# A two-layer graph kernel on eight cores: the order of the calls on four engines chosen anew

## The chip, the cores and the metric

One Trainium2 chip, all 8 of its cores. Each core takes one batch element; nothing is exchanged between cores, and one launch computes all. The metric is the time on the device in microseconds (us), that of the slowest core. Engines: PE (TensorE), DVE (VectorE), ACT (ScalarE), POOL (GpSimd), SP (SyncE, whose queue issues the DMAs).

## The reference

Two graph layers over 1024 nodes with 256 features, each with a residual and a layer norm. Cut to what matters:

```python
# x: 8 x 1024 x 256, adj: 8 x 1024 x 1024, kernel: 256 x 256, W: 256 x 512, all float32
t0  = relu((adj @ x) @ kernel) * (row of x is not all zero)
x1  = layernorm(x + t0)
agg = (adj @ x1) / maximum(rowsum(adj), 1e-6)
out = layernorm(x1 + relu(concat([x1, agg], axis=2) @ W.T))
```

## The kernel before

The 1024 nodes are 8 rows of 128. Layer 0 first projects, y = x @ kernel, and then aggregates, adj @ y; layer 1 projects x1 by both halves of W at once (u for the node itself, z for its neighbours) and then aggregates adj @ z. Products of float32 are made of float16 parts on TensorE: each operand is scaled by a power of two and split into a high and a low part, and three of the four products are summed in one PSUM bank (high by high, high by low, low by high). Only the first row of layer 0 (`aggregate_plain`, L292) is done in float32, as its scale isn't known yet, and so is the projection y.

Every engine has one list of calls, written out by hand; an engine works through its list in order, and each call begins with the semaphores that it waits for. A call that waits holds up everything behind it on its engine. Nothing else orders the work. Buffers have fixed places.

What the steps do, by engine:

- PE: after 17 warm-up matmuls (L413) come `top_across` (L397) and `top_everywhere` (L402), which spread the largest magnitude of the kernel matrix over the partitions; `project_y` (L235, float32) for the first half of the nodes and `project_y_heads` / `project_y_rests` (L245, L257) for the second; `transpose_x` (L370); `sum_x` (L275) for the scale of y; `sum_rows` (L265) for the mask; `sum_magnitudes(c)` (L282), one column that gives the scale of row c of adj (or of W, c = T). Then layer 0 row by row: `high_y_high`, `high_y_low`, `low_y_high` (L303, L323, L329), each over blocks first to end; at most three rows are open at once, as there are three banks. Layer 1: `project_uz_high(i)` and `project_uz_low(i)` (L378, L390) need the transposed x1 of row i and, for the low one, `w_low`; `aggregate1(i, first, end)` (L338) does the three matmuls of each block, and needs `z_low` of that block and `adj_low(i)`; the last row is split by columns in three (L360).
- ACT: `abs_adj(i)` (L554) reads a row of adj for its magnitude; `w_high` (L591), `x1_high` (L604), `root` (L595), `take_z`, `take_u` (L614, L618), and `transpose_first` (L608), which issues the DMA that transposes x1 of row 0. The other seven transposes are on SP's queue (L173); each waits for `x1_low`, the first of them also for the one of ACT.
- POOL: `adj_high(i)` (L201) and `norm0(i)` (L205).
- DVE: `set_scale(c)` (L704), `adj_low(i)` (L720), `w_low` (L726), `add_x`, `sums`, `variance`, `inverse_root` and `negate_mean` for the layer norms, `keep_degree` (L775), `x1_low` (L781), `z_low` (L785), and at the end `divide`, `residual`, `norm1`.

The chain of a row of layer 0 is: `abs_adj` (ACT), `sum_magnitudes` (PE), `set_scale` (DVE), `adj_high` (POOL), `adj_low` (DVE), the three products (PE), `add_x`, `sums`, `variance` (DVE), `root` (ACT), `inverse_root` (DVE), `norm0` (POOL), `x1_high` (ACT), `x1_low` (DVE), a transpose (DMA), `project_uz` (PE), `take_z` (ACT), `z_low` (DVE), `aggregate1` (PE).

Of the kernel before, what the change touches and what calls it, by code (L numbers as in the profile page):

```python
# [7 lines left out]
def graph_layers(nc: bass.Bass, adjt: bass.AP, x: bass.AP, xt: bass.AP, k0: bass.AP, w1: bass.AP, out: bass.AP):  # L8
# [7 lines left out]
    T = adjt.shape[0]  # L16
# [26 lines left out]
    OF_W, COLUMNS = T, T + 1  # L43

    ctx = ExitStack()
    with ctx:
# [137 lines left out]
        def _(pool):  # L184
# [49 lines left out]
        def _(pe):  # L234
# [212 lines left out]
            sum_magnitudes(2)  # L447
            high_y_high(1, 2, 8)
            high_y_low(1, 0, 4)
            sum_magnitudes(3)  # L450
            high_y_low(1, 4, 8)
            low_y_high(1, 0, 4)
            high_y_high(2, 0, 4)
            low_y_high(1, 4, 6)
            sum_magnitudes(T)
            low_y_high(1, 6, 8)
            high_y_high(3, 0, 4)
# [24 lines left out]
            low_y_high(5, 0, 4)  # L482
            aggregate1(2, 0, 1)
# [609 lines left out]
```

## Time and profile before

| what | value |
|---|---|
| median of 2 runs | 75.44 us (75.31 to 75.57) |
| the profiled execution | 75.41 us; span of its slowest core, 3, 73.6 us |
| spans of the eight cores | 72.8 to 73.6 us |
| busy: PE, PE's weight loads, DVE, ACT, POOL | 67.3, 53.1, 52.0, 35.0, 17.9 us |
| moved by DMA | 9.27 MB, mean 126 GB/s |
| chain that ended last, shares of the span | PE 62%, DVE 24%, DMA 5%, issue 5% |

The span is counted from a core's first to its last instruction; some 1.8 us lie outside it. Matmuls are pipelined: the duration of one in the profile reaches into the next ones, so what a run of them costs is read from start to start. The slices of the page divide the span of 73.6 us by 40, which is 1.84 us each.

### The profile page before, as it was taken

The numbers are of one execution on the slowest core, as the hardware profiler recorded it, in microseconds if no ns is written. First come the engines' busy times: TensorE is split into PE (matmuls) and PEld (weight loads), VectorE is DVE, ScalarE is ACT, GpSimd is POOL, SyncE is SP. The second block draws the span as 40 slices with busy tenths as digits, with TensorE's granted clock in tenths as the row PEclk, the third lists the DMA queues.
The fourth block names the chain that finished last, engine by engine and source line by source line (L and its number), as shares of the span: only waits on it lengthen the run. The fifth ranks groups of instructions, "written<-read, shape, count | busy, mean of one in ns | idle before, by whom it ended". The sixth has DMA issues, their size and how long they took to land.

```text
span 73.6 us, 1597 instructions; the slowest of 8 cores (72.8 to 73.6 us)
## 1 busy us (share of the span) xinstructions
PE 67.3 (91%) x566; PEld 53.1 (72%) x566; DVE 52.0 (71%) x175; ACT 35.0 (48%) x83; POOL 17.9 (24%) x34
## 2 busy tenths in 40 slices
PE   4979999999999999997999999999999999999500
PEld 3748799987888886854787666758658888889500
DVE  0063347599899969999799779744013989999960
ACT  5261847579979189970847224528033021131110
POOL 5100330060929077429411440230000000000000
PEclk9999999999999999999999999999999999999995
DMA  0996999999999970300033023003300000008412
GB/s 0 256 198 192 265 318 321 327 352 318 312 345 325 295 108 0 72 12 0 0 71 71 12 60 71 0 9 71 71 0 0 0 9 0 0 0 269 163 50 92
DMA packets 7095, 9.27 MB, mean 126 GB/s; under 512 B 4656, under 2 KB 4912, under 8 KB 6960
## 3 DMA queue, kind: packets, MB, share of 16 engines
q1 hardware_dynamic: 6544, 9.05, 42.4%
q10 hardware_dynamic: 544, 0.13, 1.7%
q8 instruction: 4, 0.07, 0.4%
q14 instruction: 3, 0.02, 0.2%
HBM read 7.08 MB, written 1.05 MB: 110 GB/s over the span
## 4 chain that ended last, share of the span: by engine, by line
PE 62%; DVE 24%; DMA 5%; issue 5%; ACT 1%; DVEq 0%
PE agg_ps L327 7%; PE agg_ps L333 7%; PE agg_ps L321 7%; PE uz_ps L240 6%; PE agg_ps L299 5%; DMA k_in<-k 5%; DVE pre L825 4%; PE uz_ps L394 4%; PE uz_ps L388 4%; PE uz_ps L387 4%; DVE stats L745 3%; DVE res L773 3%; DVE pre L830 2%; DVE pre L736 2%; PE tr_ps L354 2%
## 5 line engine op out<-in xcount | busy, mean ns | idle before, releaser
L203 POOL TENSOR_SCALAR adj_h<-adj_in,scale 128x1024 f16<-128x1024 f32 x8 | 10.0, 1250 | 10.2 <-DVE scale L707 10.1
L601 ACT ACTIVATE std<-moments,eps 128x1 f32<-128x1 f32 x16 | 4.6, 292 | 14.4 <-DVE moments L750 14.3
L723 DVE SCALAR_TENSOR_TENSOR adj_l<-adj_in,scale,adj_h 128x1024 f16<-128x1024 f32 x8 | 10.1, 1268 | 0.0
L558 ACT ACTIVATE adj_l<-adj_in 128x1025 bf16<-128x1025 f32 x8 | 8.4, 1051 | 1.9 <-issue 1.8
L208 POOL TENSOR_SCALAR x<-pre,less_mean,rstd 128x256 f32<-128x256 f32 x8 | 5.4, 681 | 13.7 <-DVE less_mean L754 7.9
L333 PE MATMUL agg_ps<-y_h,adj_l 128*128 128x257 f16 x56 | 8.1, 273 | 0.5 <-DVE adj_l L723 0.5
L321 PE MATMUL agg_ps<-y_h,adj_h 128*128 128x257 f16 x56 | 7.8, 273 | 0.0
L327 PE MATMUL agg_ps<-y_l,adj_h 128*128 128x256 f16 x56 | 7.8, 271 | 0.0
L787 DVE SCALAR_TENSOR_TENSOR z_l<-uz_ps,z_h 128x256 f16<-128x256 f32 x8 | 3.4, 421 | 5.6 <-ACT z_h L616 5.6
L333 PEld LDWEIGHTS agg_ps<-y_h,adj_l 128*128 128x128 f16 x56 | 5.2, 98 | 1.8 <-DVE adj_l L723 0.9
L354 PE MATMUL agg_ps<-z_h,adj_h 128*128 128x256 f16 x24 | 6.5, 273 | 0.0
L356 PE MATMUL agg_ps<-z_h,adj_l 128*128 128x256 f16 x24 | 6.5, 273 | 0.0
L355 PE MATMUL agg_ps<-z_l,adj_h 128*128 128x256 f16 x24 | 6.5, 272 | 0.0
L321 PEld LDWEIGHTS agg_ps<-y_h,adj_h 128*128 128x128 f16 x56 | 5.3, 98 | 1.6
L606 ACT ACTIVATE x_parts<-x 128x256 f16<-128x256 f32 x8 | 3.3, 410 | 6.7 <-POOL x L208 6.7
L745 DVE BATCH_NORM_STATS2 stats<-pre 128x6 f32<-128x256 f32 x15 | 6.3, 420 | 0.1
L388 PE MATMUL uz_ps<-w_h,x1t 128*128 128x512 f16 x16 | 6.1, 379 | 0.0
L387 PE MATMUL uz_ps<-w_h,x1t 128*128 128x512 f16 x16 | 6.1, 378 | 0.0
L327 PEld LDWEIGHTS agg_ps<-y_l,adj_h 128*128 128x128 f16 x56 | 5.2, 97 | 0.7
L783 DVE TENSOR_TENSOR x_parts<-x,x_parts 128x256 f16<-128x256 f32 x8 | 3.5, 436 | 1.8 <-ACT x_parts L606 1.7
L413 PE MATMUL agg_ps<-warm 128*128 128x256 f16 x17 | 3.8, 420 | 1.1 <-DVE warm L889 1.1
L240 PE MATMUL uz_ps<-k_in,xt_in 128*128 128x256 f32 x16 | 4.7, 430 | 0.0
(129 smaller groups left out, 161.1 us busy)
## 6 DMA issues: line engine op xcount, KB each, us to landing
adj_in<-adjt SPq DMA_DIRECT2D x8, 512.0 KB, 13.0
xt_in<-xt SPq DMA_DIRECT2D x4, 256.0 KB, 5.6
x_in<-x SPq DMA_DIRECT2D x1, 1024.0 KB, 16.6
w_in<-w SPq DMA_DIRECT2D x1, 512.0 KB, 12.9
out<-res SPq DMA_DIRECT2D x1, 512.0 KB, 3.5
k_in<-k SPq DMA_DIRECT2D x1, 256.0 KB, 3.6
out<-res SPq DMA_DIRECT2D x1, 256.0 KB, 2.6
out<-res SPq DMA_DIRECT2D x2, 128.0 KB, 2.0
```

The lines of the kernel that those rows point to most:

```text
L203: nc.gpsimd.tensor_scalar(adj_h[:, i], adj_in[:, i, 0:N], col(scale, i), 1.0, ALU.mult, ALU.mult).then_inc(adjh_ready, 1)
L240: last = nc.tensor.matmul(y_pair(p)[:, t], xt_in[:, p, k, t * P:(t + 1) * P], k_in[:, k], start=(k == 0), stop=(k == FT - 1))
L321: nc.tensor.matmul(agg_ps[i % 3][:, 0:F + 1], adj_block(adj_h, i, k), y_h[:, k, 0:F + 1], start=(k == 0), stop=False)
L327: nc.tensor.matmul(agg_ps[i % 3][:, 0:F], adj_block(adj_h, i, k), y_l[:, k], start=False, stop=False)
L333: last = nc.tensor.matmul(agg_ps[i % 3][:, 0:F + 1], adj_block(adj_l, i, k), y_h[:, k, 0:F + 1], start=False, stop=(k == T - 1))
L354: nc.tensor.matmul(bank[:, 0:F], adj_block(adj_h, i, k), z_h[:, k], start=(k == 0), stop=False)
L355: nc.tensor.matmul(bank[:, 0:F], adj_block(adj_h, i, k), z_l[:, k], start=False, stop=False)
L387: nc.tensor.matmul(uz_ps[i % 2][:], x1t[:, i, 0, k], w_h[:, k], start=(k == 0), stop=False)
L388: nc.tensor.matmul(uz_ps[i % 2][:], x1t[:, i, 1, k], w_h[:, k], start=False, stop=False)
L558: nc.scalar.activation(adj_l[:, i, 0:N + 1].bitcast(bf16), adj_in[:, i, 0:N + 1], ACT.Abs, accum_out=col(mag, i)).then_inc(mag_ready[i], 1)
L723: nc.vector.scalar_tensor_tensor(adj_l[:, i, 0:N], adj_in[:, i, 0:N], col(scale, i), adj_h[:, i], ALU.mult, ALU.subtract).then_inc(adjl_re ...
L745: nc.vector.bn_stats(stats[:, layer, i], pre1[:, i] if layer else pre0[:, i]).then_inc(stats_ready[layer], 1)
```

## The change

Only the lists of calls change: their order on PE, DVE, ACT and POOL, and the places at which PE's runs of blocks are divided. No operation, engine, buffer or wait inside a call is another. SP's list stays. The core of the diff (what is left out is of the same kind, and stands on PE between the parts shown, on ACT and DVE in the middle and on DVE in the last stage):

```diff
@@ -216,17 +216,17 @@
             adj_high(1)
             adj_high(2)
             adj_high(3)
+            adj_high(4)
             norm0(0)
-            adj_high(4)
-            norm0(1)
             adj_high(5)
             adj_high(6)
+            norm0(1)
+            norm0(2)
             adj_high(7)
-            norm0(2)
             norm0(3)
             norm0(4)
+            adj_high(0)
             norm0(5)
-            adj_high(0)
             norm0(6)
             norm0(7)
...
@@ -412,26 +412,26 @@
             for _ in range(WARM_UPS):
                 nc.tensor.matmul(agg_ps[2][:, 0:2 * P], warm[:, 0:P], warm[:], start=True, stop=True)
             top_across()
+            top_everywhere()
             project_y(0, 0)
-            transpose_x(0)
             project_y(0, 1)
-            top_everywhere()
             project_y(1, 0)
             project_y(1, 1)
+            transpose_x(0)
             project_y_heads(2, 0)
-            transpose_x(1)
+            project_y_rests(2, 0)
             sum_x(0)
             sum_x(1)
             sum_x(2)
             sum_x(3)
             end_sum_x()
-            project_y_rests(2, 0)
             project_y_heads(2, 1)
+            project_y_rests(2, 1)
             project_y_heads(3, 0)
             project_y_rests(3, 0)
             project_y_heads(3, 1)
-            project_y_rests(2, 1)
             project_y_rests(3, 1)
+            transpose_x(1)
...
             sum_rows(4)
             sum_rows(5)
             sum_rows(6)
-            aggregate_plain(0, 2)
+            sum_magnitudes(1)
             sum_rows(7)
-            sum_magnitudes(1)
-            aggregate_plain(2, 8)
+            aggregate_plain(0, 6)
...
-            high_y_high(2, 4, 8)
-            high_y_low(2, 0, 4)
             sum_magnitudes(4)
+            high_y_low(3, 0, 4)
             high_y_low(2, 4, 8)
-            high_y_high(3, 4, 8)
-            high_y_low(3, 0, 4)
-            low_y_high(2, 0, 8)
-            high_y_high(4, 0, 4)
             high_y_low(3, 4, 8)
-            high_y_high(4, 4, 8)
-            high_y_low(4, 0, 4)
-            low_y_high(3, 0, 4)
-            high_y_low(4, 4, 8)
+            low_y_high(2, 0, 4)
+            high_y_high(4, 0, 6)
+            low_y_high(2, 4, 6)
+            high_y_high(4, 6, 8)
+            high_y_low(4, 0, 2)
             sum_magnitudes(5)
+            low_y_high(3, 0, 2)
+            high_y_low(4, 2, 6)
+            low_y_high(2, 6, 8)
+            high_y_low(4, 6, 8)
+            low_y_high(3, 2, 4)
+            sum_magnitudes(6)
+            low_y_high(4, 0, 2)
             low_y_high(3, 4, 8)
-            low_y_high(4, 0, 8)
-            sum_magnitudes(6)
+            low_y_high(4, 2, 6)
+            high_y_high(5, 0, 6)
+            low_y_high(4, 6, 8)
+            high_y_high(5, 6, 8)
+            high_y_low(5, 0, 2)
+            high_y_high(6, 0, 2)
+            high_y_low(5, 2, 4)
+            high_y_high(6, 2, 6)
             project_uz_high(0)
-            high_y_high(5, 0, 8)
-            high_y_low(5, 0, 8)
             sum_magnitudes(7)
+            high_y_high(6, 6, 8)
+            high_y_low(6, 0, 2)
+            high_y_low(5, 4, 8)
+            low_y_high(5, 0, 8)
             project_uz_low(0)
-            high_y_high(6, 0, 4)
             project_uz_high(1)
-            low_y_high(5, 0, 4)
+            high_y_high(7, 0, 4)
+            project_uz_low(1)
+            high_y_high(7, 4, 6)
             aggregate1(2, 0, 1)
-            low_y_high(5, 4, 8)
-            project_uz_low(1)
-            high_y_high(7, 0, 4)
-            high_y_high(6, 4, 8)
-            high_y_high(7, 4, 8)
-            high_y_low(7, 0, 4)
-            high_y_low(6, 0, 4)
+            high_y_low(6, 2, 4)
+            sum_magnitudes(0)
+            high_y_low(6, 4, 6)
+            high_y_high(7, 6, 8)
+            high_y_low(6, 6, 8)
...
+            project_uz_high(7)
+            aggregate1(3, 2, 3)
+            project_uz_low(7)
+            aggregate1(0, 6, 7)
             aggregate1(4, 0, 1)
-            aggregate1(1, 1, 2)
-            aggregate1(3, 1, 2)
-            project_uz_high(4)
-            aggregate1(1, 2, 3)
-            project_uz_low(4)
-            aggregate1(3, 2, 3)
-            aggregate1(2, 2, 3)
-            aggregate1(0, 0, 2)
-            project_uz_high(5)
-            aggregate1(1, 3, 4)
-            project_uz_low(5)
-            aggregate1(2, 3, 5)
-            aggregate1(3, 3, 4)
-            aggregate1(0, 2, 3)
-            aggregate1(1, 4, 6)
-            aggregate1(3, 4, 5)
-            project_uz_high(6)
+            aggregate1(1, 5, 7)
+            aggregate1(0, 7, 8)
+            aggregate1(1, 7, 8)
+            aggregate1(2, 5, 6)
+            aggregate1(3, 3, 5)
+            aggregate1(2, 6, 7)
+            aggregate1(3, 5, 6)
+            aggregate1(2, 7, 8)
+            aggregate1(3, 6, 8)
             aggregate1(5, 0, 1)
-            project_uz_high(7)
-            project_uz_low(6)
-            project_uz_low(7)
-            aggregate1(0, 3, 7)
-            aggregate1(3, 5, 6)
-            aggregate1(0, 7, 8)
-            aggregate1(1, 6, 8)
-            aggregate1(4, 1, 2)
+            aggregate1(4, 1, 3)
+            aggregate1(6, 0, 1)
+            aggregate1(4, 3, 4)
             aggregate1(5, 1, 2)
-            aggregate1(2, 5, 7)
-            aggregate1(3, 6, 7)
-            aggregate1(2, 7, 8)
-            aggregate1(3, 7, 8)
-            aggregate1(5, 2, 3)
-            aggregate1(4, 2, 5)
-            aggregate1(5, 3, 4)
-            aggregate1(4, 5, 8)
+            aggregate1(4, 4, 8)
+            aggregate1(5, 2, 4)
+            aggregate1(6, 1, 2)
             aggregate1(5, 4, 8)
-            aggregate1(6, 0, 8)
+            aggregate1(6, 2, 8)
             aggregate1_last(0)
             aggregate1_last(1)
             aggregate1_last(2)
...
             x_scaled(1)
-            abs_adj(2)
-            abs_adj(3)
             relu_first()
             abs_w()
+            w_high()
+            abs_adj(4)
+            x_scaled(2)
             root(0, 0)
-            abs_adj(4)
-            w_high()
+            x_scaled(3)
+            abs_adj(5)
             x1_high(0)
+            abs_adj(6)
             root(0, 1)
-            x_scaled(2)
             transpose_first()
-            abs_adj(5)
-            x_scaled(3)
-            abs_adj(6)
+            root(0, 2)
             x1_high(1)
...
             top_of_k()
-            rest_of_k()
             top_of_tops()
             row_of_top()
             square_of_top()
             xt_split(0)
+            rest_of_k()
             xt_split(1)
             scale_of_y()
+            keep_y(2)
             keep_y(1)
+            keep_y(3)
+            set_scale(1)
             y_low(0)
-            keep_y(3)
...
-            keep_degree(2)
             adj_low(4)
             set_scale(5)
+            x1_low(0)
+            keep_degree(2)
             add_x(2)
-            epsilon(2)
+            set_scale(6)
             sums(0, 2)
+            inverse_root(0, 1)
+            variance(0, 2)
+            degrees(0)
+            negate_mean(0, 1)
+            keep_degree(3)
             add_x(3)
-            variance(0, 2)
-            set_scale(6)
+            sums(0, 3)
+            units(4)
+            variance(0, 3)
+            epsilon(4)
+            keep_degree(4)
+            negate_mean(0, 2)
             x1_low(1)
-            w_low()
-            keep_degree(3)
-            epsilon(3)
-            add_x(4)
-            sums(0, 3)
             inverse_root(0, 2)
-            negate_mean(0, 2)
-            variance(0, 3)
-            set_scale(7)
             adj_low(5)
             units(5)
+            units(6)
+            set_scale(7)
+            negate_mean(0, 3)
+            w_low()
+            inverse_root(0, 3)
+            add_x(4)
+            sums(0, 4)
+            x1_low(2)
             z_low(0)
-            degrees(0)
+            epsilon(5)
             invert_w()
...
             divide_part(0)
+            variance(1, 6)
             residual_part(0)
             divide_part(1)
             sums_part(0)
             residual_part(1)
             divide_part(2)
-            variance(1, 6)
+            sums_part(1)
             residual_part(2)
-            sums_part(1)
+            inverse_root(1, 6)
             sums_part(2)
-            inverse_root(1, 6)
             variance(1, 7)
```

## Rows read from the trace of the kernel before

**Rows 1.** Spans and granted clock of the cores: core 6.

```profile
core 6: 73.6 us, clock 0.983
```

**Rows 2.** The page, core 3, part 2: 40 slices, busy tenths, granted clock.

```profile
PE   4979999999999999997999999999999999999500
...
PEclk9999999999999999999999999999999999999995
DMA  0996999999999970300033023003300000008412
```

**Rows 3.** Timeline of PE, core 3: start, us, engine, line, [idle before <- releaser].

```profile
32.98 0.38 PE L388 MATMUL uz_ps<-w_h,x1t 128*128 128x512 f16 x1
33.81 0.62 PE L333 MATMUL agg_ps<-y_h,adj_l 128*128 128x257 f16 x4 [0.45 <-DVE adj_l L723]
```

**Rows 4.** Timeline, core 3, the end: PE's last block, DVE's last part.

```profile
68.95 0.19 PE L367 MATMUL agg_ps<-z_h,adj_l 128*128 128x64 f16 x1
...
69.26 0.28 DVE L835 SCALAR_TENSOR_TENSOR pre<-agg_ps,rdeg,u 128x64 f32<-128x64 f32 x1
```

**Rows 5.** Timeline, core 6, the start: PE and DVE.

```profile
1.06 3.81 PE L413 MATMUL agg_ps<-warm 128*128 128x256 f16 x17 [1.06 <-DVE warm L889]
...
4.60 0.69 DVE L853 TENSOR_REDUCE k_mag<-k_in 128x1 f32<-128x512 f32 x1 [3.60 <-DMA k_in<-k]
...
5.43 0.37 PE L400 MATMUL agg_ps<-ident,k_mag 128*1 128x128 f32 x1 [0.57 <-DVE k_mag L853]
...
5.60 1.35 PE L240 MATMUL uz_ps<-k_in,xt_in 128*128 128x256 f32 x4
...
5.87 0.27 DVE L861 TENSOR_REDUCE k_top<-agg_ps 1x1 f32<-1x128 f32 x1
...
6.18 0.27 DVE L866 TENSOR_SCALAR k_row<-ones_row,k_top 1x128 f32<-1x128 f32 x1
...
6.78 0.38 PE L375 MATMUL agg_ps<-ident,xt_in 128*128 128x128 f32 x2
...
7.96 0.48 PE L406 MATMUL agg_ps<-k_row,ones_row 1*128 1x128 f32 x2
...
8.38 2.00 PE L240 MATMUL uz_ps<-k_in,xt_in 128*128 128x256 f32 x8
```

**Rows 6.** Chain that ended last, core 3, merged pieces: start, us, what.

```profile
23.83 0.89 PE agg_ps L333 x8
...
42.13 0.22 PE uz_ps L387
```

**Rows 7.** Timeline, core 3: `w_high`; from a sum to its scale.

```profile
22.15 1.13 ACT L593 ACTIVATE w_h<-w_in,scale 128x1024 f16<-128x1024 f32 x1
...
27.21 0.17 PE L287 MATMUL sum_ps<-mag,down 128*128 128x1 bf16 x1
...
27.42 0.16 DVE L707 TENSOR_SCALAR scale<-sum_ps 128x1 uint32<-128x1 uint32 x1 [0.67 <-PE sum_ps L287]
```

**Rows 8.** The page, part 5, groups: busy us, mean ns | idle before, releaser.

```profile
L208 POOL TENSOR_SCALAR x<-pre,less_mean,rstd 128x256 f32<-128x256 f32 x8 | 5.4, 681 | 13.7 <-DVE less_mean L754 7.9
...
L606 ACT ACTIVATE x_parts<-x 128x256 f16<-128x256 f32 x8 | 3.3, 410 | 6.7 <-POOL x L208 6.7
```

**Rows 9.** Timeline, core 3: passes of DVE and POOL over 1024 columns that overlap.

```profile
29.09 1.22 POOL L203 TENSOR_SCALAR adj_h<-adj_in,scale 128x1024 f16<-128x1024 f32 x1 [0.30 <-DVE scale L707]
...
29.25 2.14 DVE L728 SCALAR_TENSOR_TENSOR w_l<-w_in,scale,w_h 128x1024 f16<-128x1024 f32 x1
...
32.47 1.28 DVE L723 SCALAR_TENSOR_TENSOR adj_l<-adj_in,scale,adj_h 128x1024 f16<-128x1024 f32 x1
...
32.65 2.08 POOL L203 TENSOR_SCALAR adj_h<-adj_in,scale 128x1024 f16<-128x1024 f32 x1 [2.34 <-DVE scale L707]
```

**Rows 10.** The tile `x1t`, its DMAs: first core 3, then core 0.

```profile
DMA to landing us min/median/max: 2.4/2.4/3.8
...
DMA to landing us min/median/max: 2.4/2.4/4.7
```

More of the change, by code:

```diff
@@ L452, in _ @@
-            low_y_high(1, 0, 4)
-            high_y_high(2, 0, 4)
+            high_y_high(1, 4, 8)
+            high_y_low(1, 0, 6)
+            high_y_high(2, 0, 6)
+            sum_magnitudes(T)
+            high_y_low(1, 6, 8)
+            low_y_high(1, 0, 2)
+            high_y_high(2, 6, 8)
+            high_y_low(2, 0, 2)
+            low_y_high(1, 2, 4)
+            high_y_high(3, 0, 2)
+            high_y_low(2, 2, 4)
+            high_y_high(3, 2, 6)
             low_y_high(1, 4, 6)
-            sum_magnitudes(T)
+            high_y_high(3, 6, 8)
@@ L490, in _ @@
-            high_y_low(6, 0, 4)
+            high_y_low(6, 2, 4)
[3 more added lines that the diff above has]
+            high_y_low(6, 6, 8)
+            project_uz_high(2)
+            low_y_high(6, 0, 2)
+            high_y_low(7, 0, 2)
+            low_y_high(6, 2, 6)
+            project_uz_low(2)
+            low_y_high(6, 6, 8)
+            high_y_low(7, 2, 4)
             aggregate1(1, 0, 1)
-            sum_magnitudes(0)
-            high_y_low(6, 4, 8)
@@ L494, in _ @@
-            low_y_high(6, 0, 4)
             high_y_low(7, 4, 8)
-            low_y_high(6, 4, 8)
-            project_uz_high(2)
-            project_uz_low(2)
+            low_y_high(7, 0, 2)
+            aggregate1(1, 1, 2)
+            low_y_high(7, 2, 8)
+            project_uz_high(3)
+            project_uz_low(3)
+            aggregate1(0, 0, 2)
             aggregate1(3, 0, 1)
-            low_y_high(7, 0, 4)
-            project_uz_high(3)
-            low_y_high(7, 4, 8)
             aggregate1(2, 1, 2)
-            project_uz_low(3)
@@ L537, in _ @@
-            aggregate1(5, 2, 3)
-            aggregate1(4, 2, 5)
-            aggregate1(5, 3, 4)
-            aggregate1(4, 5, 8)
+            project_uz_high(4)
+            project_uz_low(4)
+            aggregate1(1, 2, 3)
+            aggregate1(3, 1, 2)
+            aggregate1(0, 2, 3)
+            aggregate1(2, 2, 3)
+            aggregate1(0, 3, 4)
+            aggregate1(2, 3, 4)
+            aggregate1(1, 3, 4)
+            project_uz_high(5)
+            project_uz_low(5)
+            aggregate1(0, 4, 5)
@@ new lines, in _ @@
+            aggregate1(2, 4, 5)
+            project_uz_high(6)
+            project_uz_low(6)
+            aggregate1(1, 4, 5)
+            aggregate1(0, 5, 6)
+            project_uz_high(7)
+            aggregate1(3, 2, 3)
+            project_uz_low(7)
+            aggregate1(0, 6, 7)
+            aggregate1(4, 0, 1)
+            aggregate1(1, 5, 7)
[4 more added lines that the diff above has]
+            aggregate1(2, 6, 7)
@@ L694, in _ @@
             root(1, 3)
+            take_u(6)
+            take_u(7)
             root(1, 4)
-            take_u(7)
             root(1, 5)
@@ L910, in _ @@
+            units(2)
+            y_low(2)
+            set_scale(3)
+            add_x_first()
             y_low(3)
-            set_scale(3)
-            units(2)
-            add_x_first()
             sums(0, 0)
-            variance(0, 0)
+            set_scale(OF_W)
             keep_degree(0)
             adj_low(2)
+            epsilon(2)
+            units(3)
+            adj_low(3)
+            variance(0, 0)
+            set_scale(4)
+            keep_degree(1)
+            add_x(1)
@@ L918, in _ @@
+            epsilon(3)
+            sums(0, 1)
             negate_mean(0, 0)
-            set_scale(OF_W)
             inverse_root(0, 0)
-            add_x(1)
-            set_scale(4)
-            sums(0, 1)
-            epsilon(1)
-            keep_degree(1)
-            variance(0, 1)
-            units(3)
-            units(4)
-            x1_low(0)
-            adj_low(3)
-            negate_mean(0, 1)
-            inverse_root(0, 1)
-            keep_degree(2)
+            variance(0, 1)
@@ L970, in _ @@
-            negate_mean(0, 4)
-            x1_low(3)
-            epsilon(5)
-            set_scale(0)
-            z_low(1)
-            sums(0, 5)
+            x1_low(3)
+            inverse_root(0, 4)
+            set_scale(0)
+            sums(0, 5)
+            adj_low(7)
+            negate_mean(0, 4)
+            degrees(1)
+            units(7)
+            z_low(1)
+            keep_degree(5)
             variance(0, 5)
-            adj_low(7)
+            add_x(6)
+            sums(0, 6)
@@ L978, in _ @@
             x1_low(4)
-            keep_degree(6)
-            epsilon(6)
-            negate_mean(0, 5)
-            inverse_root(0, 5)
-            degrees(1)
-            add_x(6)
-            z_low(2)
-            x1_low(5)
-            sums(0, 6)
-            degrees(2)
-            variance(0, 6)
-            adj_low(0)
-            keep_degree(7)
-            degrees(3)
+            variance(0, 6)
+            negate_mean(0, 5)
+            epsilon(7)
+            degrees(2)
+            adj_low(0)
@@ L1005, in _ @@
             negate_mean(0, 7)
+            z_low(4)
             x1_low(7)
+            degrees(3)
+            degrees(4)
             z_low(5)
             z_low(6)
+            degrees(5)
             z_low(7)
```

110 lines of the change are left out of this document (49 added, 61 removed).

## The prediction

> **What bounds the kernel now.** I read the spans of the cores first: the time is that of the slowest core; the page is of core 3, with 73.6 us, and core 6 is as long [rows 1]. The profiled execution took 75.41 us, so 1.8 us lie around the span; the median of the runs shown is 75.44, and I make the sum against 75.41. Next the slices of the page: TensorE reads 9 from the fourth to the thirty-seventh save for one 7, the nineteenth, which is 33.1 to 35.0 us [rows 2]. No other engine is as full. Third, the timeline of TensorE on core 3. After its start it waits in one place worth naming, just there: the last pass of an L388 starts at 32.98 and lasts 0.22 to the next issue, and the next block, of L333, starts at 33.81, so 0.61 us are lost to `adj_low(5)` [rows 3]; I take the same for core 6, whose lists are the same. Last the end: TensorE issues its final block at 68.95, DVE takes up the last part at 69.26, and from there to 73.6 follow a few dependent DVE and ACT steps and the store [rows 4]. So the end is TensorE's end plus 4.3, and TensorE's end is its start, plus its work, plus its waits. The work is the same before and after: every call stays and no operand changes. A new order can win only those 0.61, something at the end, and whatever little gaps there are; it can lose wherever it makes TensorE wait.
>
> **The start.** `top_everywhere` moves from behind `project_y(0, 1)` to right behind `top_across`. It waits for `row_of_top`, which waits for `top_of_tops`, which waits for `top_across`; before, two projections covered that chain, now nothing stands between. I take core 6, the later of the two slowest [rows 5]. `top_across` starts at 5.43 and ends at 5.80; `top_of_tops` starts at 5.87, `row_of_top` at 6.18 and ends at 6.45. From a DVE end to a waiting TensorE start it is 0.14 (4.60 + 0.69 = 5.29 to 5.43). So L406 can start at 6.59. It holds the engine for 0.42 (7.96 to 8.38), and `project_y(0, 0)` starts at 7.01 where it started at 5.60. There it took 1.18 (to 6.78), since its first passes still ran at the lower clock level; at 0.24 a pass (8 in 2.00, less the drain of the last) it takes 0.96 and ends at 7.97, 1.19 later than before. The 0.42 of L406 no longer come later, so the net is **+0.77**. `rest_of_k` leaves its place ahead of `top_of_tops`, but that cannot start before `top_across` ends, which gives at most 0.07: lower bound 0.70. If the first projection still takes 1.18, it is 0.98. I take 0.77. Nothing in front of TensorE absorbs it: after the start it runs through, and what stands behind L406 on its queue is all the work of the kernel. `rest_of_k` itself is needed only by `project_y_heads(2, 0)`, behind four projections and a transpose (over 4 us), so that move costs nothing.
>
> **The early middle.** `set_scale(1)` goes ahead of the second `y_low`, `aggregate_plain` is no longer cut at 2, and the three-term blocks of rows 1 to 4 are cut in twos and sixes. A block costs 0.11 (eight in 0.89), a pass of L387 0.22 [rows 6]; cutting costs nothing, since weights are loaded for each block anyway. One wait is possible: on ACT `w_high` now stands ahead of `abs_adj(4)`. From `sum_magnitudes(T)` to `sum_magnitudes(4)` TensorE has 24 blocks, 2.67. The chain beside it is a hand-over of 0.21 to `set_scale(OF_W)` (27.21 to 27.42), about as much to ACT, 1.13 for `w_high`, at most as much for `abs_adj(4)`, and 0.1 back: 2.8 [rows 7]. Bounds 0 and 0.25; I take 0.05, as the pieces overlap at their ends.
>
> **The first rows of layer 1.** `w_low` moves behind `set_scale(7)`, close ahead of `project_uz_low(0)`, which needs it. From `sum_magnitudes(6)` to `project_uz_low(0)` TensorE has 46 blocks, 5.11, four passes of 0.22 and a small sum: 6.1. Beside it runs: `set_scale(6)` (an estimate of 0.3: the hand-over of 0.21 and the rest of `add_x(2)`, which stands ahead of it), a hand-over of 0.2, `adj_high(6)` 1.22, `norm0(1)` 0.68, `x1_high(1)` 0.41, `x1_low(1)` as long, 0.1, `adj_low(5)` 1.28, four small DVE steps, issued closer than the 0.16 of one [rows 7], estimated at 0.25, `w_low`, and 0.1 [rows 8, 9]. With `w_low` at 1.28, as the like-sized `adj_low(5)`, that is 6.2: a wait of **0.1**. Now rows 9: `w_low` took 2.14 when a POOL pass had begun 0.16 ahead of it, and the POOL pass took 2.08 when `adj_low(5)` had begun 0.18 ahead. The one that begins second waits for the other. After the change `norm0(2)` and `adj_high(7)` stand on POOL just when `w_low` is due; if `adj_high(7)` goes through first, `w_low` ends 1.2 later. Bounds 0 and 1.2. I take 0.1, since DVE issues `w_low` some 0.1 after `set_scale(7)` and POOL needs a hand-over of 0.2.
> [...]
>
> **The transposes.** `transpose_first` goes behind `abs_adj(6)` and `root(0, 1)` on ACT, which is later than before. `sum_magnitudes(6)` needs `abs_adj(6)` too, and from it TensorE has 30 blocks, 3.3, to `project_uz_high(0)`: the transpose is issued 3.1 to 3.8 ahead of its use, by whether ACT or TensorE is the later there. From issue to landing a transpose took 2.4 as a rule; the slowest, the first of its kernel, took 3.8 on core 3 and 4.7 on core 0 [rows 10], beside loads that are over by its new place (the DMA share falls at slice 15, 25.8 to 27.6 us, and stays low [rows 2]). Bounds 0 and 1.6. The next transpose, on SP's queue, waits for it and for `x1_low(1)`. I take 0.2 for both together, nearer to nothing, because of the empty queues.
>
> **The late middle and the end.** The runs of `aggregate1` come in another order, and the last `project_uz` rows fall among them. Each `z_low` and each `adj_low` that a run needs is due 0.1 to 3 us ahead by the same additions; I allow 0.05 (0 to 0.3). At the end 40 blocks of three matmuls each (`aggregate1`, by its calls) instead of 37 stand behind the end of row 0, so DVE may begin its last chain 1.0 us (3 x 3 x 0.11) earlier against TensorE's end. It wins little by this, as the last part waits for TensorE anyway [rows 4]; `variance(1, 6)` leaves the chain behind 69.26: **-0.1** (0 to -0.3).
>
> **Sum.** Start +0.77; waits in the middle 0.05 + 0.1 + 0.2 + 0.05 = 0.4 in place of 0.61, so -0.2; end -0.1. That is +0.47, and 75.41 becomes **75.9 us**.
>
> **The rivals.** *The port.* POOL's `adj_high(7)` gets ahead of `w_low`, and `project_uz_low(0)` waits 1.2 in place of 0.1: 77.0, slower than before by 2.1%. It decides as soon as the POOL pass begins ahead. For it speaks 2.14 at 29.25, against it 1.28 at 32.47 [rows 9].
> *The clock.* On core 6 the warm-up ran at the lower of the two levels, 1.2 GHz (17 matmuls of 256 columns in 3.81, 0.22 each, twice the 0.11 of later), and the rise to 2.4 GHz came inside `project_y(0, 0)` [rows 5]; the granted clock reads 9 in both, so the spacing alone tells them apart there. The new wait of 0.8 stands just ahead of that point. If the rise comes only after two more projections, they cost 0.96 more each: 77.8. Against it: after TensorE's end the granted clock still reads 9 in the slice from 69.9 to 71.8 [rows 2], and the wait of 0.57 ahead of `top_across` did not keep the level down.
> [...]
> *The transpose is late.* It lands after 4.7, and `project_uz_high(0)`, 3.45 behind its issue in the middle of the two, waits 1.25 in place of 0.2: 77.0. It decides from a landing time of 3.5 on. For it speaks core 0's 4.7 [rows 10], against it that the loads are over.
> *The waits of the middle vanish.* If all 0.61 go and nothing comes in their place, 75.41 + 0.77 - 0.61 - 0.1 = 75.4, even. For it speaks that `w_low`'s 2.14, which made `adj_low(5)` late, is out of its way.
>
> **How the numbers follow.** My forecast 0.52, the port 0.15, the clock 0.08, the late transpose 0.10, the even case 0.15. The range goes from 75.1 (the even case with the larger gain at the end) to 77.3 (port or transpose with their spread), which leaves out the clock and the outer tails. About 2% can be told from no change here, so 73.9 and 76.95 are the limits. Slower: the clock 0.08 and about half of the port and of the late transpose, 0.20 in all. Faster by 2% would need 1.5 us out of a TensorE that loses 0.61: 0.03. Within 2%: 0.77.
>
> **What would show it.** Right: TensorE idle for 0.7 to 1.0 between L400 and L406 on all cores, `row_of_top` as its releaser; `project_y(0, 0)` 1.3 to 1.4 later than before, relative to `top_across`; no wait over 0.3 between 20 and 56 us; the span of the slowest core near 74.1. The port would show as `w_low` over 2 us with a POOL pass ahead and a wait at L394; the clock as L240 passes of over 0.4 beyond 7 us; the transpose as a wait at L387. It would be wrong if TensorE did not stand still at L406, or if a wait that I called covered, such as one for `adj_low(0)` or a `z_low`, were longer than 0.5.

## The result and the profile after

The change makes the kernel **slower**: the median is 78.8 us (77.15 to 86.01) against 75.51 for the kernel before on the same chip, ratio 1.030 [1.022, 1.037]. The profiled execution took 78.59 us, with 76.8 us of span on its slowest core, again core 3. In some executions of this kernel and of its variants a part of the cores has a mean granted clock of 0.82 to 0.84, and the time is 85 to 86 us; the ratios leave out those and what lies over 1.5% above the fastest (the 1.030 rests on three executions, 77.15 to 78.24, while the eight below 80 us have a median of 78.6), except in e3 and e7 below, where every execution was at 86.

First the spans of the cores, which answer to [rows 1]:

```profile
core 0: 73.6 us, clock 0.990
core 1: 76.6 us, clock 0.986
core 2: 76.6 us, clock 0.984
core 3: 76.8 us, clock 0.985
core 4: 75.1 us, clock 0.980
core 5: 76.5 us, clock 0.985
core 6: 74.9 us, clock 0.977
core 7: 75.1 us, clock 1.000
```

Before, the eight were within 0.8 us; now there are three kinds, near 73.6, 75 and 76.7, though all run the same lists. The timeline of PE on core 3 at the start, beside [rows 5], shows where it splits (start, us, engine, line, [idle before <- releaser]):

```profile
3.59 1.27 PE L413 MATMUL agg_ps<-warm 128*128 128x256 f16 x5
5.45 0.37 PE L400 MATMUL agg_ps<-ident,k_mag 128*1 128x128 f32 x1 [0.58 <-DVE k_mag L876]
6.59 0.76 PE L406 MATMUL agg_ps<-k_row,ones_row 1*128 1x128 f32 x2 [0.77 <-DVE k_row L889]
7.28 6.54 PE L240 MATMUL uz_ps<-k_in,xt_in 128*128 128x256 f32 x16
13.66 0.38 PE L375 MATMUL agg_ps<-ident,xt_in 128*128 128x128 f32 x2
13.80 0.48 PE L251 MATMUL tr_ps<-k_r,xt_r 128*128 128x256 f32 x2
```

And the same stretch on core 0:

```profile
3.80 0.60 PE L413 MATMUL agg_ps<-warm 128*128 128x256 f16 x4
4.40 0.27 PE L400 MATMUL agg_ps<-ident,k_mag 128*1 128x128 f32 x1
5.44 0.46 PE L406 MATMUL agg_ps<-k_row,ones_row 1*128 1x128 f32 x2 [0.77 <-DVE k_row L889]
5.83 3.72 PE L240 MATMUL uz_ps<-k_in,xt_in 128*128 128x256 f32 x16
...
9.52 0.48 PE L251 MATMUL tr_ps<-k_r,xt_r 128*128 128x256 f32 x2
```

The wait at L406 is 0.77 on both, and on all eight cores. Behind it come the four calls of `project_y`, each with four records of L240 in the trace, called passes here. The sixteen passes take 3.72 on core 0, where they start 0.216 apart, and 6.54 on core 3, where twelve of them are 0.427 apart: these are the two levels, the higher and the lower. The warm-up matmuls show them as 0.109 and 0.213 from start to start. No view gives a frequency: the 1.2 and 2.4 GHz of the recorded texts are names for these two levels (256 columns in 0.213 and in 0.109 us are 1.20 and 2.35 columns a ns). On core 0 the level had risen within the warm-up (five matmuls of L413 in 1.27 on core 3, four in 0.60 on core 0; its last are 0.109 apart). So it had on core 4: its passes take 3.75, and its 75.1 comes from the middle (59.6 from the first L251 to the last L367) and the end (5.5). Core 6 shows the other way to lose it: there the warm-up had ended at the higher level (0.109 apart), and the granted clock falls behind the wait, to 0.72 and 0.71, with passes 0.427 apart (windows of 3 us: busy PE, PEld, DVE, ACT, POOL, then the granted clock, DMA share, GB/s):

```profile
3.00:6.00 3.00, 1.72 (x10) 0.98 (x8) 1.24 (x3) 1.24 (x3) 0.00 (x0) 1.00 1.01 205
6.00:9.00 3.00, 2.89 (x10) 2.37 (x11) 0.29 (x1) 0.95 (x3) 0.16 (x1) 0.72 0.97 238
9.00:12.00 3.00, 3.00 (x13) 2.47 (x12) 2.29 (x3) 1.59 (x5) 1.04 (x2) 0.71 0.99 314
12.00:15.00 3.00, 3.00 (x31) 2.96 (x30) 1.29 (x3) 1.77 (x3) 0.00 (x0) 1.00 1.13 318
```

On core 3 the granted clock reads 1.00 in all these windows while twelve of its passes are 0.427 apart; only the spacing tells the level there.

The same stretch of core 3 in the kernel before:

```profile
5.24 0.37 PE L400 MATMUL agg_ps<-ident,k_mag 128*1 128x128 f32 x1 [0.37 <-DVE k_mag L853]
5.41 1.64 PE L240 MATMUL uz_ps<-k_in,xt_in 128*128 128x256 f32 x4
6.88 0.38 PE L375 MATMUL agg_ps<-ident,xt_in 128*128 128x128 f32 x2
7.10 1.03 PE L240 MATMUL uz_ps<-k_in,xt_in 128*128 128x256 f32 x4
8.06 0.48 PE L406 MATMUL agg_ps<-k_row,ones_row 1*128 1x128 f32 x2
8.47 1.99 PE L240 MATMUL uz_ps<-k_in,xt_in 128*128 128x256 f32 x8
10.12 0.59 PE L251 MATMUL tr_ps<-k_r,xt_r 128*128 128x256 f32 x2
```

The three parts of core 3's span, to compare with before: `top_across` starts at 5.45 (5.24 before); from it to the first L251 it is 8.35 (before 4.88, from 5.24 to 10.12), and in it lies the loss, 3.47; from the first L251 to the last L367 it is 58.22 (72.02 less 13.80) where it was 58.83 (68.95 [rows 4] less 10.12), a gain of 0.61; the end behind it is 4.78 against 4.65. Together 0.21 + 3.47 - 0.61 + 0.13 = 3.20, the 76.8 less 73.6.

Of the 3.47, read from start to start, 2.30 are the passes (6.38 from 7.28 to 13.66; before 1.47, 0.96 and 1.65, which is 4.08) and 0.77 the wait. The other 0.40 are `top_across`, which is drained before the wait (0.20), and L406 (0.69 where it held the engine for 0.41), less 0.08 of the transposes.

What PE waits for on core 3 after its start, and the pair of [rows 9] as it stands now:

```profile
PE agg_ps L406 <- DVE k_row L889: 0.8, 1, 0.8
PE agg_ps L400 <- DVE k_mag L876: 0.6, 1, 0.6
PE sum_ps L287 <- ACT adj_l L581: 0.2, 1, 0.2
```

```profile
35.84 1.27 DVE L751 SCALAR_TENSOR_TENSOR w_l<-w_in,scale,w_h 128x1024 f16<-128x1024 f32 x1
35.96 2.14 POOL L203 TENSOR_SCALAR adj_h<-adj_in,scale 128x1024 f16<-128x1024 f32 x1
```

The 0.61 of [rows 3] is gone, and `w_low` passed first, as on every other core.

### The profile page after: what moved, and what is told of

The parts are those of the page before. It is cut to its first block, busy times and chain, and to the rows that moved or that the text cites. A ratio compares the mean times of both kernels' runs of the same rounds, so it can differ in the third digit from the quotient of the medians.

```text
span 76.8 us, 1597 instructions; the slowest of 8 cores (73.6 to 76.8 us)
## 1 busy us (share of the span) xinstructions
PE 69.6 (91%) x566; PEld 54.9 (71%) x566; DVE 53.1 (69%) x175; ACT 35.2 (46%) x83; POOL 19.0 (25%) x34
## 3 DMA queue, kind: packets, MB, share of 16 engines
HBM read 7.08 MB, written 1.05 MB: 106 GB/s over the span
## 4 chain that ended last, share of the span: by engine, by line
PE 70%; DVE 9%; DMA 5%; ACT 5%; issue 4%; POOL 3%; ACTq 0%; DVEq 0%
PE uz_ps L240 8%; PE agg_ps L333 5%; DMA k_in<-k 5%; PE uz_ps L394 5%; PE agg_ps L299 5%; PE uz_ps L387 5%; PE uz_ps L388 4%; PE agg_ps L321 4%; PE agg_ps L327 3%; PE agg_ps L355 3%; PE agg_ps L356 3%; PE agg_ps L354 3%; ACT adj_l L581 3%; PE sum_ps L356 2%; PE tr_ps L355 2%
## 5 line engine op out<-in xcount | busy, mean ns | idle before, releaser
L208 POOL TENSOR_SCALAR x<-pre,less_mean,rstd 128x256 f32<-128x256 f32 x8 | 6.6, 822 | 10.6 <-DVE less_mean L777 5.9
L321 PE MATMUL agg_ps<-y_h,adj_h 128*128 128x257 f16 x56 | 9.0, 273 | 0.0
L333 PE MATMUL agg_ps<-y_h,adj_l 128*128 128x257 f16 x56 | 9.0, 273 | 0.0
L327 PE MATMUL agg_ps<-y_l,adj_h 128*128 128x256 f16 x56 | 8.7, 271 | 0.0
L639 ACT ACTIVATE z_h<-uz_ps 128x256 f16<-128x256 f32 x8 | 3.1, 382 | 8.4 <-PE uz_ps L394 8.4
L240 PE MATMUL uz_ps<-k_in,xt_in 128*128 128x256 f32 x16 | 6.5, 596 | 0.0
L333 PEld LDWEIGHTS agg_ps<-y_h,adj_l 128*128 128x128 f16 x56 | 5.3, 97 | 1.1
L806 DVE TENSOR_TENSOR x_parts<-x,x_parts 128x256 f16<-128x256 f32 x8 | 4.1, 518 | 2.7 <-ACT x_parts L629 2.5
L240 PEld LDWEIGHTS uz_ps<-k_in,xt_in 128*128 128x128 f32 x16 | 4.9, 317 | 1.4 <-issue 0.2
```

What stands on the lines that cost most here:

```text
L240: last = nc.tensor.matmul(y_pair(p)[:, t], xt_in[:, p, k, t * P:(t + 1) * P], k_in[:, k], start=(k == 0), stop=(k == FT - 1))
L321: nc.tensor.matmul(agg_ps[i % 3][:, 0:F + 1], adj_block(adj_h, i, k), y_h[:, k, 0:F + 1], start=(k == 0), stop=False)
L327: nc.tensor.matmul(agg_ps[i % 3][:, 0:F], adj_block(adj_h, i, k), y_l[:, k], start=False, stop=False)
L333: last = nc.tensor.matmul(agg_ps[i % 3][:, 0:F + 1], adj_block(adj_l, i, k), y_h[:, k, 0:F + 1], start=False, stop=(k == T - 1))
```

## The experiments

The theory: the pause of 0.8 ahead of the projection, whose own price was foreseen, leaves TensorE at the lower level through most of the projection, and this is what the change costs. The rivals: the wait alone, or the rest of the new order.

**e1: `top_everywhere` put back.** The kernel after with

```diff
             top_across()
-            top_everywhere()
             project_y(0, 0)
             project_y(0, 1)
+            top_everywhere()
```

> The changed kernel with one call put back: top_everywhere stands again behind project_y(0, 1), as before; every other order is the new one. Theory A (the wait at top_everywhere and the clock level that it spoils are the whole loss): no wait at L406, all 16 passes of L240 at 0.24 us once the level has risen, and the rest of the new order is worth its 0.6 us in the middle: 74.9 us, between 74.6 and 75.3, ratio to before 0.993. Theory B (the new order of the middle or the moved transposes cost time too): 76.5 or more. Theory C (the y-projection is slow because its transposes were moved behind it, whatever stands ahead): 77.5 or more, with L240 passes of 0.43 past 8 us.

Measured: ratio 1.008 [1.003, 1.013]. So the place of this one call is most of the loss (2.2 of 3.0%): the sixteen passes take 4.0 to 4.9 on all cores and L406 waits no more. But it isn't faster than before, as theory A wanted; theory B, that the rest of the new order costs time too, fits with its median of 76.6. PE now has waits that the late start had covered; core 7:

```profile
PE uz_ps L387 <- DMA x1t<-x_parts: 0.8, 1, 0.8
PE tr_ps L255 <- DVE k_rest L880: 0.8, 1, 0.8
PE sum_ps L287 <- ACT adj_l L581: 0.2, 1, 0.2
```

The wait for `k_rest` stands on five cores (0.3 to 1.0), that for the first transpose on five (0.7 to 2.0): on core 4 the transpose is issued at 28.52 and lands 5.3 later.

**e2: `top_everywhere` early, alone.** The kernel before with it right behind `top_across()`, nothing else.

> The kernel before with one call moved: top_everywhere right behind top_across, nothing else. Theory A: a wait of 0.8 us ahead of L406, then L240 passes of 0.43 for some us on several cores; the loss of the changed kernel without its gain of 0.6: 78.6 to 79.6 us. Theory B: only the wait itself counts: 76.2 to 76.5. Theory C: as before, 75.5 to 76.3, since the transpose of x still stands inside the projections.

Measured: four of six executions were at 85, so there is no ratio; the other two took 77.12 and 78.47. The profile is of the second. Its cores are of the same kinds: on cores 3 to 7 the passes take 3.9 and the spans are 73.5 to 73.9, on 0 to 2 they take 5.5 to 6.7 and the spans are 75.4 to 76.6. Core 1:

```profile
4.78 0.37 PE L400 MATMUL agg_ps<-ident,k_mag 128*1 128x128 f32 x1
5.94 0.76 PE L406 MATMUL agg_ps<-k_row,ones_row 1*128 1x128 f32 x2 [0.79 <-DVE k_row L866]
6.63 2.08 PE L240 MATMUL uz_ps<-k_in,xt_in 128*128 128x256 f32 x4
8.50 0.63 PE L375 MATMUL agg_ps<-ident,xt_in 128*128 128x128 f32 x2
8.93 4.63 PE L240 MATMUL uz_ps<-k_in,xt_in 128*128 128x256 f32 x12
```

This one move brings the wait and the lower level by itself, without the rest of the change. Where the level held, the wait can be priced alone: on cores 3 to 7 it is 5.14 from `top_across` to the first L251, with the same calls in it as the 4.29 of cores 1, 2 and 4 of the kernel before. That is 0.85.

**e3: the wait filled.** The kernel after with four more warm-up matmuls between `top_across()` and `top_everywhere()`.

> The changed kernel with four more of the warm-up matmuls between top_across and top_everywhere: they fill the wait of 0.8 us with work (0.88 us at the lower level, 0.44 at the higher) and change nothing else; top_everywhere still starts as late. Theory A (TensorE's standing still there holds or throws the clock to 1.2 GHz): the wait stays as time, 0.8 to 0.9, but L240 runs at 0.24 a pass soon after, so 75.6 to 76.2 us. Theory B (the order, not the level): as the changed kernel, 78 to 79. If it stays at 78 with slow L240, the level does not hang on this gap.

Measured: 85.88 (85.53 to 86.11), ratio 1.129. Neither theory has this. The passes take 3.7 to 4.0 on six cores, as theory A says, and 5.4 to 5.5 on two, and what is left of the wait is 0.34 at most; but cores 0, 1, 4 and 5 then fall to a granted clock of 0.81 at 10 to 12 us and keep it, with spans of 83.1 to 83.7 where the other four have 73.5 to 74.9.

**e4: one projection in between.** The kernel after with `top_everywhere()` between `project_y(0, 0)` and `project_y(0, 1)`.

> The changed kernel with top_everywhere one call later, between project_y(0, 0) and project_y(0, 1). The chain from top_across to row_of_top takes 0.9 to 1.1 us, one projection 0.96, so the wait at L406 falls from 0.8 to 0.2 or less. Theory A: 74.9 to 75.4 us, as with the call put back all the way. If the level needs no wait at all there: 76 to 77, between the two.

Measured: four executions, 75.94 to 79.63, too spread for a ratio. In the profile one projection is enough to cover the chain (no wait at L406; passes 4.0 to 4.8), and seven of the cores have 72.9 to 73.8; the eighth, with 77.8, waits 1.1 for `k_rest` and 2.1 for the first transpose, as in e1. Two more cores wait 0.8 and 0.9 for `k_rest`.

**e5 and e6: the other waits taken away too.** e6 is e1 with `rest_of_k` back behind `top_of_k`; e5 moves, besides, `project_uz_high(0)` behind 16 blocks (the 28 of the expectation is a miscount), both with the edit of e1:

```diff
             top_of_k()
+            rest_of_k()
             top_of_tops()
...
             xt_split(0)
-            rest_of_k()
...
             high_y_high(6, 2, 6)
-            project_uz_high(0)
             sum_magnitudes(7)
...
             low_y_high(5, 0, 8)
+            project_uz_high(0)
             project_uz_low(0)
```

> The kernel after with three of its moves undone or eased: top_everywhere back behind project_y(0,1), rest_of_k back right behind top_of_k on DVE, and on TensorE project_uz_high(0) moved behind the 28 blocks that stand between it and project_uz_low(0). Theory A (the new order of the rest is good, and what was left to lose once the start is repaired are the wait for k_rest at L255, 0.3 to 1.1, and the wait for the first transpose at L387, 0.7 to 2.1): both waits are gone on all cores, spans of all cores 72.5 to 73.3, and the time is 0.4 to 0.8 below the kernel before in the same call (ratio 0.990 to 0.995). Rival B (the new order loses elsewhere too, as in its later rows): the waits are gone and the time is still equal to before or above (ratio 1.000 to 1.008). Rival C (the wait moves on: project_uz_low(0) or take_z then is late): a wait of 0.5 or more at L394 or in the next two rows, ratio about 1.005.

> The kernel after with only top_everywhere and rest_of_k put back; project_uz_high(0) stays where the change put it. Theory A (the first transpose sets the slowest core): no wait at L255, the waits of 0.7 to 2.1 at L387 stay on three to five cores, and the slowest core is one of these, 75 to 77.5 of span; ratio 1.00 to 1.01, as without rest_of_k. Rival B (the wait for k_rest set the time, and the late transposes of the one profile were a chance of that execution): ratio 0.990 to 0.995.

Measured: e6 1.005 [1.001, 1.009], e5 1.011 [1.004, 1.018]. The five executions of e5 go from 76.13 to 84.08. The wait for `k_rest` is gone in both; that for the first transpose stays in e6 (0.7, 1.2 and 1.8 on three cores) and is gone from all but core 7 in e5 (0.5). Rival B of e5 holds: with a timely start PE asks for the magnitudes before they are there. On core 4 of e5, PE and then ACT:

```profile
PE sum_ps L287 <- ACT adj_l L581: 2.1, 4, 1.0
```

```profile
13.19 1.06 ACT L581 ACTIVATE adj_l<-adj_in 128x1025 bf16<-128x1025 f32 x1 [1.38 <-DMA adj_in<-adjt]
```

`abs_adj(1)` waits for the load of adj, and `sum_magnitudes(1)`, which the new order has ahead of all of `aggregate_plain`, waits 0.95 for it; three later ones wait 0.25 to 0.47. The slowest core of that execution, core 2 with 75.3, loses its time elsewhere, at the start: there the projection waits 0.54 for x behind `top_across`, its sixteen passes take 5.77, and the middle has no loss (58.65). From the first L251 to the last L367, 58.8 in the kernel before on core 3, e5 takes 58.6 to 60.4. After the change itself the same split shows: 58.2 to 58.5 on the six cores that are late, 58.6 and 59.6 on the two that aren't, 0 and 4. What the new order gains in the middle it gains, as a rule, where PE is late: of the eleven cores in all profiles of the new order at full clock whose first L251 comes behind 11.5 us, ten take 58.2 to 58.7 and one, of e11, 59.2. The rule isn't strict, as core 7 of e4 takes 58.21 from 9.91.

**e7: more warm-up.** The kernel after with `WARM_UPS = 22` in place of 17.

> The kernel after with 22 warm-up matmuls in place of 17: they fill the wait of 0.3 to 0.6 ahead of top_across, and the wait of 0.8 ahead of top_everywhere stays. Theory A (the two pauses together, with almost nothing between them, keep or throw TensorE at 1.2 GHz; more work ahead of the one pause lets the higher level hold): the 16 passes of L240 take 3.7 to 4.5 on most cores in place of 5.4 to 6.7, top_across comes up to 0.5 later, spans 73.6 to 74.6, time 1.5 to 2.5 below that of the kernel after (76.2 to 77.3). Rival B (the one pause of 0.8 is enough by itself): the passes still take 5.4 to 6.7 on most cores and the time is 78.5 to 79.5.

Measured: 86.34 (86.21 to 86.39), ratio 1.142. The passes take 3.72 on all eight cores, behind the same wait of 0.77: more work ahead of the pause and the level holds, as theory A says. The time is another matter. The granted clock by windows of 2 us on core 0 (columns as above):

```profile
8.00:10.00 2.00, 2.00 (x11) 1.75 (x10) 1.29 (x2) 0.78 (x3) 0.48 (x2) 1.00 0.89 274
10.00:12.00 2.00, 2.00 (x20) 1.85 (x19) 0.85 (x2) 0.97 (x4) 0.32 (x1) 0.97 1.15 317
12.00:14.00 2.00, 2.00 (x18) 2.00 (x17) 1.29 (x2) 1.67 (x4) 0.00 (x0) 0.81 0.88 289
```

**e8: a longer pause in the kernel before.** `WARM_UPS = 12`, the old order.

> The kernel before with 12 warm-up matmuls in place of 17 and nothing else changed: the pause ahead of top_across grows from 0.2 to 0.6 to about 1.3 to 1.7, and top_across and the projection begin when they did, as they wait for the largest of the kernel matrix. Theory A (it is a pause ahead of the projection that leaves TensorE at 1.2 GHz there, and not the new order as such): the 16 passes of L240 take 5.4 to 6.7 in place of 4.1 to 4.7 on most cores, and the time rises by 1.0 to 2.3, ratio 1.013 to 1.03. Rival B (a pause there costs only its own length, and this one lies beside a wait): the passes take what they took, ratio 0.998 to 1.003.

Measured: four executions, 76.83 to 78.40, ratio 1.018 [1.012, 1.025], by theory A. `top_across` starts when it did; the projection begins at its old time and is slower on five of the eight cores, whose first passes now run at the lower level (on core 1 the first two fours start 0.427 apart, the others 0.216). Core 1:

```profile
2.74 1.06 PE L413 MATMUL agg_ps<-warm 128*128 128x256 f16 x4
5.04 0.37 PE L400 MATMUL agg_ps<-ident,k_mag 128*1 128x128 f32 x1 [1.24 <-DVE k_mag L853]
5.21 2.00 PE L240 MATMUL uz_ps<-k_in,xt_in 128*128 128x256 f32 x4
...
7.42 1.91 PE L240 MATMUL uz_ps<-k_in,xt_in 128*128 128x256 f32 x4
...
9.79 1.99 PE L240 MATMUL uz_ps<-k_in,xt_in 128*128 128x256 f32 x8
```

Four passes in 2.00 and four in 1.91; on its cores 5 to 7 they take 1.10 and 1.03. A pause there, without anything of the new order and beside a wait that cost nothing, costs 1.4 us. e8 has five matmuls less as well as a longer pause; core 7 of e10, below, has the pause alone.

**e9, e11, e12: what brings 0.81.** e9 is the kernel before with 22 warm-ups; e12 is e9 with the sixteen passes in one run (`transpose_x(0)` and `top_everywhere()` behind them); e11 is e7 with the run broken by `transpose_x(0)`, the wait at L406 kept.

> The kernel before with 22 warm-up matmuls in place of 17: no pause ahead of top_across, which comes up to 0.5 later. Theory A (with more warm-up the rise to 2.4 GHz comes ahead of the projection, and a projection at that level on all cores from the start is followed by a granted clock of 0.83, as in the kernel after with 22 warm-ups): the passes take 3.7 to 3.9 on all cores, the granted clock falls to 0.83 before 12 us on all cores and stays, time 84 to 87. Rival B (the granted clock of 0.83 came from the new order or from the wait at L406): passes 3.7 to 3.9, granted clock 1.0, time within 0.5 of the kernel before.

> The kernel after with 22 warm-up matmuls, as the run with 22 before it, and with transpose_x(0) put back between project_y(0,0) and project_y(0,1), so that the 16 float32 passes no longer run as one uninterrupted block. The wait of 0.8 at L406 stays. Theory A (the granted clock of 0.83 follows one uninterrupted run of the 16 float32 passes at 2.4 GHz on many cores): the passes still take 3.7 to 4.0 net of the transpose, the granted clock stays 1.0, and the time is that of the kernel before plus the wait and the later top_across, 76.2 to 76.9. Rival B (the 0.83 follows the pause behind warm-up at 2.4 GHz, whatever comes next): granted clock 0.81 from about 10 us on all cores, 85.5 to 86.5.

> The kernel before with 22 warm-up matmuls and with transpose_x(0) and top_everywhere moved behind project_y(1,1): no pause ahead of the projection, and its 16 float32 passes in one uninterrupted run. Theory A (the uninterrupted run brings the 0.83): granted clock 0.81 from about 10 us on many cores, 84 to 87. Rival B (the pause of 0.8 between warm-up and projection brings it): granted clock 1.0, passes 3.7 in all, time 75.6 to 76.4, as the kernel before with 22 warm-ups.

Measured: e9 75.79 to 77.28 in ten executions, none at 85, ratio 1.007 [1.004, 1.010] for a `top_across` that starts at 5.3 to 5.7 (4.6 to 5.4 before); e11 three of four at 86, the fourth 78.49; e12 seven of ten near 76 (ratio 1.004 [1.002, 1.007]) and three near 85.7. In the executions of e11 and e12 at 85 to 86, which have no profile, it shows as a mean of 0.824 to 0.839 over the span. So an early rise alone doesn't bring it (e9); it is frequent where `top_everywhere` stands ahead of the projection (e2, e3, e7, e11, and three of eleven after the change), and an unbroken run of passes behind a long warm-up has it at times without that (e12), as has one execution of e5, with 0.85 to 0.90 on four cores. Neither is the cause by itself, and what sets it off stays open.

The profile of e11 is that of its 78.49. More warm-up does not hold the level in every case: on seven cores the passes take 3.89, but on core 2, which waits 0.75 ahead of `top_across` and 0.77 ahead of L406, they take 5.41, at a granted clock of 0.83 from 6 to 9 us and 0.60 from 9 to 12 us.

**e10: the wait of the middle filled.** The kernel before with `high_y_high(6, 4, 8)` moved ahead of `project_uz_high(1)`.

> The kernel before with one move alone: the four blocks high_y_high(6, 4, 8) go ahead of project_uz_high(1) and low_y_high(5, 0, 4), so that 0.44 of work stands where TensorE waits for adj_low(5). Theory A (the 0.61 of the middle is a wait that work can fill, on the slowest core too): the wait at L333 is 0.1 to 0.2, ratio 0.993 to 0.996. Rival B (what is filled there comes back as a later wait, for an x1t, a z_low or a magnitude, as it did in the new order once its start was timely): ratio 0.998 to 1.002 and a new wait of 0.3 or more behind 35 us.

Measured: ratio 0.999 [0.996, 1.001]. The wait at L333 is below 0.2 on PE, `sum_magnitudes(0)` comes 0.43 earlier against the first L251 on core 1 (27.52 behind it, 27.95 before), and yet from the first L251 to the last L367 it is 58.81 there, as before (58.80). It is given back later: two waits that the kernel before doesn't have stand at later rows, on that core's weight loads:

```profile
44.86 0.10 PEld L387 LDWEIGHTS uz_ps<-w_h,x1t 128*128 128x128 f16 x1 [0.37 <-issue]
...
53.07 0.10 PEld L387 LDWEIGHTS uz_ps<-w_h,x1t 128*128 128x128 f16 x1 [0.27 <-DMA x1t<-x_parts]
```

That is rival B. That the rows' own chain, up to the transposed x1, sets the pace is argued from this and not shown: from the first to the last issue SP's seven transposes spread over 21.1 us in the kernel before and in e10, and over 18.2 after the change on seven of the eight cores; which of its moves does that no run has isolated.

The slowest core of this profile, core 7 with 75.6, tells something else. Its kernel matrix came late, so that it has the longer pause of e8 with all 17 warm-up matmuls and the old start:

```profile
5.92 0.37 PE L400 MATMUL agg_ps<-ident,k_mag 128*1 128x128 f32 x1 [1.05 <-DVE k_mag L852]
6.08 2.00 PE L240 MATMUL uz_ps<-k_in,xt_in 128*128 128x256 f32 x4
...
8.30 1.91 PE L240 MATMUL uz_ps<-k_in,xt_in 128*128 128x256 f32 x4
```

Eight passes run at the lower level again, 0.427 apart, behind a pause and with no other change at the start.

## Why the prediction was wrong

- **The start, the wait: right.** L406 was to start at 6.59 on core 6 behind 0.8 of waiting; it starts at 6.11 there, as `top_across` came 0.36 earlier than before, and waits 0.77 on all cores. Nothing took that up. Where the level held, the whole move costs 0.85 (e2), near the 0.77 forecast.
- **The start, the projection: the step that failed.** "at 0.24 a pass ... it takes 0.96 and ends at 7.97, 1.19 later" puts all passes at the higher level; the first projection was to start at 7.01 and the sum was +0.77. On core 3 the stretch from `top_across` to L251 grew by 3.47: the wait is as costed, but most passes run at the lower level (0.427 apart), which is 2.30 of it. L406 too held the engine for 0.69 there, and not the 0.42 of the forecast.
- **The rival that holds is the clock,** given 0.08; it was priced at 77.8, with two more projections at the lower level. The passes took 2.8 more than on core 0 (6.54 and 3.72), nearly three projections, and 2.30 more than before. The two arguments against it were bad ones. A granted clock of 9 behind TensorE's end says nothing of a level, since it reads 1.00 on core 3 with the passes 0.427 apart too. And that the wait of 0.57 ahead of `top_across` "did not keep the level down" was read from that one length of it: in e8 a pause of 0.7 to 1.2 at the same place does, on five cores of eight, and in e10 one of 1.05. For this rival speaks e3 too: with matmuls in the wait the passes take 3.7 to 4.0 on six cores, after the change on two.
- **The middle: right in sign, too small, and for another reason.** -0.2 was forecast, -0.61 measured on core 3; `sum_magnitudes(4)`, for which 0.05 was set, did not wait; the new waits are 0.22 at `sum_magnitudes(6)`, which the sum didn't name, and up to 0.3 on PEld for `w_low` (0.1). That the gain equals the 0.61 of the old wait looks like chance, since e10 shows that filling that wait gives nothing; that the gain is in the rows' chain is argued only, and e1, e5 and e6 show that it goes, on most cores, with the late start.
- **`rest_of_k` "costs nothing": wrong.** The four projections cover it where they are slow, and not on every core where they aren't. Core 4 waits 0.3 for it even after the change, and e1 and e4 up to 1.1.
- **The port, by which name the rival meant the overlap of a DVE and a POOL pass: right.** `w_low` passed first in 1.27, with a start 0.12 ahead, and POOL paid 2.14. So it was in both overlaps of [rows 9]: the pass with the earlier start took 1.22 and 1.28, the later one 2.14 and 2.08.
- **The transposes: right after the change** (the first lands in 2.5 on core 3, `project_uz_high(0)` waits 0.2 at most on PE). In e1 the rival's mechanism is there, with up to 5.3 to land, and "the loads are over" was no argument against it: on core 4, where it took the 5.3, the DMA share is 0.11 from 28 to 30 us.
- **The end: no gain.** -0.1 was forecast, +0.13 measured on core 3.

## What to carry to other kernels

A wait put in front of the first heavy matmuls cost more than its length here (0.77 of wait and 2.30 of slower passes on core 3): price it with the level at which the matmuls behind it run, by their spacing and on every core, since cores with the same list went different ways (passes of 3.72 to 6.73 after the change). An order tuned against one start time wasn't good at another: the middle that gains 0.6 us behind a late start loses on most cores behind a timely one, up to 1.6 in e5. And the wait that e10 filled was no gain (ratio 0.999), as later waits of 0.37 and 0.27 took it back: look at the time further on.

## What the runs showed of the hardware that was not expected

Cores with the same instructions and the same pause part ways: in e2 the sixteen passes take 3.9 on five cores and 5.5 to 6.7 on three, all with 0.77 to 0.90 of waiting. The length of the 17 warm-up matmuls goes with most of it, in the profiles of e2 and of the kernel after. On seven cores (3, 5, 6 and 7 of e2; 0, 4 and 6 after the change) the 17 took 3.35 to 3.59, the last gap being 0.109 to 0.147, and six of these have passes of 3.7 to 3.9, all but core 6 after the change with 5.41. On the nine where the 17 took 3.81, to the last 0.212 to 0.214 apart, eight have passes of 5.5 to 6.7; the ninth, core 4 of e2, has 3.89. Nor does a pause alone decide: core 4 of e1, whose 17 took 3.36, waits 1.07 ahead of `top_across` and runs its passes in 3.96. Why the level rises within the warm-up on one core and not on another these traces don't show.

In the profiles of e3 and e7 the granted clock reads 0.81 from 12 to 80 us, on four cores and on all eight; their mean over the span is 0.828 to 0.838. Means of 0.828 to 0.839 stand in all executions of e3 and e7, where most cores ran the projection at the higher level behind the pause (3.72 to 3.96 for the passes on six cores of e3, where the pause is filled, and 3.72 on all eight of e7), and in none of the ten of e9 (0.982 or more). It isn't a whole die that goes together: in the profile of e3 it was cores 0 and 1 of one die (0 to 3) and 4 and 5 of the other, and the other four kept 0.99 to 1.00. What goes together in all 23 executions with cores below 0.84 is pairs: 0 and 1, 2 and 3, 4 and 5, 6 and 7, from one pair to all four. And in the profile of e9 all eight cores ran the same products at a granted clock of 0.98 to 1.00.
